# Shifted-window attention: values in the keys' bank, projection ahead of the keys, and y turned behind the value sums

## The diff under test

Values go to `ps_qk`, while queries, the projection and the turned y go to `ps_vy`. In a unit's first half TensorE's order becomes transposes, scores, projection, keys, value sums, turn (it was transposes, projection, scores, value sums, turn, keys). In the second half it becomes transposes, scores, values, queries, value sums (queries came before values). GpSimd subtracts the maximum before it multiplies in both halves. VectorE adds the bias, finishes y, takes the maximum and then the row sum in the first half; it evicts y at the start of the second. ScalarE squares y in the second half and evicts values before queries.

```diff
@@ TensorE, row
                         transpose(i, n, DENSE if early or (last and k >= 2) else 0)
-                        if h == 0 and not start:
-                            if not (last and k >= 2):
-                                pe.wait_ge(s_qk, 2 * (ua + 2) + 1)
-                            project(ua - 1, (k - 1) % KU)
...
                         if h == 0:
-                            attend(h, n, ua, k % 2)
                             if not start:
...
+                                project(ua - 1, (k - 1) % KU)
+                            if not (last and k >= 2):
                                 pe.wait_ge(s_v, ua + 1)
-                                turn(ua - 1)
...
                                 keys(ua + 2, k % 2, (k + 2) % KU)
                         else:
+                            if not (last and k == KU - 1):
+                                pe.wait_ge(s_qk, 2 * (ua + 3) if not (last and k >= 2) else 2 * UNITS * (b + 1))
+                                val(ua + 1, (k + 1) % KU)
                             if not (last and k >= 1):
+                                if not start:
+                                    pe.wait_ge(s_y, ua)
                                 queries(ua + 3, (k + 1) % 2, (k + 3) % KU)
...
-                            attend(h, n, ua, k % 2)
+                        attend(h, n, ua, k % 2)
+                        if h == 0 and not start:
+                            turn(ua - 1)
@@ GpSimd, row
-                        if h == 1 and left >= AHEAD:
+                        if left >= AHEAD:
                             sub_max(i + AHEAD, n + AHEAD)
...
                             mult(i + AHEAD - 1, n + AHEAD - 1)
-                        if h == 0 and left >= AHEAD:
-                            sub_max(i + AHEAD, n + AHEAD)
@@ ScalarE, row
                         evac_pt(n)
+                        if h == 1 and not start:
+                            square(b, r if k > 0 else r - 1, (k - 1) % KU)
...
+                            if not (last and k == KU - 1):
+                                evac_v(ua + 1, (k + 1) % 2)
                             if not (last and k >= 1):
                                 evac_q(ua + 3, (k + 1) % 2)
-                            if not (last and k == KU - 1):
-                                evac_v(ua + 1, (k + 1) % 2)
@@ VectorE, row
+                        if h == 1 and not start:
...
+                            evac_y(b, r if k > 0 else r - 1, (k - 1) % KU)
                         if left >= AHEAD:
                             add_bias(ahead, n + AHEAD, edge, int(bottom))
...
                         if h == 0 and not start:
...
+                            finish_y(b, r if k > 0 else r - 1, (k - 1) % KU)
                         if left >= AHEAD:
                             row_max(ahead, n + AHEAD)
...
-                        if h == 1 and left >= AHEAD - 1:
+                        if left >= AHEAD - 1:
                             row_sum(i + AHEAD - 1, n + AHEAD - 1)
                             invert(i + AHEAD - 1, n + AHEAD - 1)
```

More of the change, by code:

```diff
@@ L485, in gn_square, with evac_q @@
                 nc.scalar.activation(gch[:], means, ACT.Square).then_inc(s_gnsqd, 1)
-            def evac_q(ua, i, bank=ps_qk):
+            def evac_q(ua, i, bank=ps_vy):
                 act.wait_ge(s_qkmm, 2 * ua + 1)
@@ L500, in evac_k, with evac_v @@
                 last.then_inc(s_qk, 1)
-            def evac_v(ua, i):
+            def evac_v(ua, i, bank=ps_qk):
                 act.wait_ge(s_vmm, ua + 1)
                 for a in range(2):
-                    src = ps_vy[N * a:N * (a + 1), 0:UW * VH].rearrange("k (w d) -> k w d", d=HD)
+                    src = bank[N * a:N * (a + 1), 0:UW * VH].rearrange("k (w d) -> k w d", d=HD)
                     dst = v[i][N * a:N * (a + 1), :, :].rearrange("k w (j a d) -> k (w j) a d", a=2, d=HD)
@@ L548, in row @@
                         if h == 0:
-                            if not start:
-                                square(b, r if k > 0 else r - 1, (k - 1) % KU)
                             if not (last and k >= 2):
@@ L569, in head @@
                 square(b - 1, ROWS - 1, KU - 1)
+                evac_v(ua + 1, 1)
+                evac_pt(2 * ua + 1)
                 moments_sqrt(b - 1)
-                evac_pt(2 * ua + 1)
                 evac_k(ua + 2, 0)
+                mean_rows(b - 1)
+                evac_ot(ua, 0)
                 evac_q(ua + 3, 1)
-                mean_rows(b - 1)
-                evac_v(ua + 1, 1)
-                evac_ot(ua, 0)
                 exp(3, 2 * ua + 3)
@@ L685, in _ @@
             for i in range(2):
-                evac_q(i, i)
+                evac_q(i, i, ps_qk)
                 evac_k(i, i)
                 if i == 0:
-                    evac_v(0, 0)
+                    evac_v(0, 0, ps_vy)
             for i in range(AHEAD - 1):
                 exp(i, i)
-            evac_q(2, 0)
+            evac_q(2, 0, ps_qk)
             sample(0, False)
@@ L801, in invert, with finish_y @@
                 nc.vector.reciprocal(rc[i % 4][:], sm[i % 2][:]).then_inc(s_rec, 1)
-            def finish_y(b, r, k, bank=ps_qk):
+            def finish_y(b, r, k, bank=ps_vy):
                 dve.wait_ge(s_ymm, UNITS * b + KU * r + k + 1)
@@ L838, in row @@
                             evac_y(b, 0, 0)
[L839 to L846, removed]
+                        if h == 1 and not start:
+                            if isinstance(r, int) and (r, k) == (1, 1):
+                                for j in range(1, BY // 2):
+                                    wait_past(dve, s_out[j], 32 * b)
+                            evac_y(b, r if k > 0 else r - 1, (k - 1) % KU)
                         if left >= AHEAD:
@@ L851, in row @@
                         if h == 0 and not start:
[L852 to L855, removed]
+                            if k0 == 2 and i == 4:
+                                dve.wait_ge(s_sqr, UNITS * b + 1)
+                            if last and k >= 2:
+                                dve.wait_ge(s_sqr, ua - 1)
+                            finish_y(b, r if k > 0 else r - 1, (k - 1) % KU)
                         if left >= AHEAD:
@@ L885, in attention @@
                 if last:
+                    dve.wait_ge(s_sqr, UNITS * (b + 1) - 1)
                     finish_y(b, ROWS - 1, KU - 1)
@@ L904, in conv_setup @@
                     finish_y(b, ROWS - 1, KU - 1)
-                    row_sum(2, n + 2)
-                    invert(2, n + 2)
+                    add_bias(3, n + 3, False, 0)
                 dve.wait_ge(s_sqr, UNITS * (b + 1))
@@ L910, in conv_setup @@
                 ts(gst2[:, 12:14], gst2[:, 0:2], 1.0 / (H * W), None, ALU.mult).then_inc(s_mcol, 1)
-                if not final:
-                    add_bias(3, n + 3, False, 0)
                 evac_y(b, ROWS - 1, KU - 1)
                 dve.wait_ge(s_grp2, b + 1)
-                group_variance(link, gst2, ps_o[0:C, 0:2] if final else ps_qk[0:C, 0:2], s_var2)
+                group_variance(link, gst2, ps_o[0:C, 0:2] if final else ps_s[0:C, 1, 0:2], s_var2)
                 if not final:
+                    row_sum(2, n + 2)
+                    invert(2, n + 2)
                     row_max(3, n + 3)
@@ L1027, in y_constant, with queries @@
                 mm(ps_vy[:, 0:C], qkvb[:, 2:3].broadcast_to([C, P]), wp[0:C, :], start=False, stop=True).then_inc(s_yrmm, 1)
-            def queries(ua, i, k, bank=ps_qk):
+            def queries(ua, i, k, bank=ps_vy):
                 pe.wait_ge(s_xn, ua + 1)
@@ L1036, in keys, with val @@
                 mm(ps_qk[0:C, :], wqkv[:, C:2 * C], xn[k], start=True, stop=True).then_inc(s_qkmm, 1)
-            def val(ua, k):
+            def val(ua, k, bank=ps_qk):
                 for wi in range(UW):
                     for a in range(2):
-                        last = mm(ps_vy[N * a:N * (a + 1), VH * wi:VH * (wi + 1)], xn[k][:, N * wi:N * (wi + 1)],
+                        last = mm(bank[N * a:N * (a + 1), VH * wi:VH * (wi + 1)], xn[k][:, N * wi:N * (wi + 1)],
                                   wqkv[:, 2 * C + VH * a:2 * C + VH * (a + 1)], start=True, stop=True)
@@ L1081, in attend, with project @@
                 last.then_inc(s_pv, 1)
-            def project(ua, k, bank=ps_qk):
+            def project(ua, k, bank=ps_vy):
                 pe.wait_ge(s_ot, ua + 1)
@@ L1107, in row @@
                         transpose(i, n, DENSE if early or (last and k >= 2) else 0)
-                        if h == 0 and not start:
-                            if not (last and k >= 2):
-                                pe.wait_ge(s_qk, 2 * (ua + 2) + 1)
-                            project(ua - 1, (k - 1) % KU)
+                        if k0 == 2 and i == 4:
+                            pe.wait_ge(s_qk, 2 * (ua + 2) + 1)
                         if not (last and i + AHEAD >= 2 * KU):
@@ L1120, in row @@
                         if h == 0:
```

(49 more changed lines are left out.)

## The computation

```python
x = x + attention(gn(x))     # per sample of x (4, 96, 128, 128)
x = x + dynamic_conv(gn(x))  # 7x7 taps a channel, made from the sample's pooled mean
# attention, 8x8 windows, shifted by 4, 6 heads of 16:
qkv = (xw @ qkv_w.T + qkv_b).reshape(-1, N, 3, HEADS, HD).transpose(2, 0, 3, 1, 4)
q, k, v = (qkv[0], qkv[1], qkv[2])
attn = jnp.einsum('bhqd,bhkd->bhqk', q * SCALE, k) + bias[None]   # + MASK at the edges
attn = jax.nn.softmax(attn, axis=-1)
out = jnp.einsum('bhqk,bhkd->bhqd', attn, v).transpose(0, 2, 1, 3).reshape(-1, N, DIM)
out = out @ proj_w.T + proj_b
```

## Where the time went without the edit

| what | before |
| --- | --- |
| time, three runs | 1744.95 us (1743.49 to 1744.96) |
| profiled execution: its own time, its span | 1743.63 us, 1741.7 us |
| TensorE busy | 1428.9 us, 82% |
| VectorE busy | 1197.4 us, 69% |
| ScalarE busy | 1098.6 us, 63% |
| GpSimd busy | 890.9 us, 51% |
| mean time of VectorE's bias add, maximum, row sum | 932, 948, 945 ns |
| VectorE's `finish_y` (L806), ScalarE's query eviction (L490) | 743, 760 ns |
| TensorE's query, key and projection products | 1.10, 1.02, 1.07 us each in the timeline |
| GpSimd's `normalise` (L405), in the timeline | 0.76 us |

### Profiler output for the unedited kernel

The page is one execution under the profiler, slowest core; times in us unless marked ns, Lnnn a source line. Parts: engine busy times, 40 slices in busy tenths (PEclk is TensorE's granted clock), DMA queues, the critical chain, the costliest instruction groups (busy, mean ns, idle before and its releaser), DMA issues.

```text
span 1741.7 us, 52800 instructions
## 1 busy us (share of the span) xinstructions
PE 1428.9 (82%) x21430; PEld 905.7 (52%) x21430; DVE 1197.4 (69%) x2103; ACT 1098.6 (63%) x1920; POOL 890.9 (51%) x842
## 2 busy tenths in 40 slices
PE   5588888887988888878797888888798888888786
PEld 2255555554665555555465555555456555555455
DVE  4377788766667788767556877876665776776644
ACT  0277777766467777767446777776645777777534
POOL 0266666654106666666113766665510667667400
PEclk8599999988899999999799999998889999999998
DMA  9013322211562222211354223221146211110265
GB/s 219 5 30 83 84 71 69 57 39 39 113 188 76 65 65 69 69 40 40 88 120 152 67 78 84 73 61 39 31 106 177 75 38 37 38 37 22 50 129 170
DMA packets 95213, 134.49 MB, mean 77 GB/s; under 512 B 18808, under 2 KB 68184, under 8 KB 94168
## 3 DMA queue, kind: packets, MB, share of 16 engines
q1 hardware_dynamic: 87656, 126.85, 28.3%
q10 hardware_dynamic: 7408, 5.61, 1.5%
HBM read 78.02 MB, written 27.70 MB: 61 GB/s over the span
## 4 chain that ended last, share of the span: by engine, by line
PE 35%; ACT 17%; POOL 16%; issue 16%; DVE 8%; SPq 4%; DMA 3%; POOLq 0%; ACTq 0%; DVEq 0%
PE ps_qk L1085 8%; POOL area L389 7%; POOL area L394 5%; ACT v L508 5%; ACT area L524 4%; PE ps_t L1229 4%; POOL xn L405 3%; PE ps_s L1053 3%; PE ps_qk L1036 3%; PE ps_o L1079 3%; PE ps_qk L1032 3%; PE ps_vy L1042 2%; ACT kk L498 2%; ACT q L490 2%; PE ps_qk L1229 2%
## 5 line engine op out<-in xcount | busy, mean ns | idle before, releaser
L389 POOL TENSOR_TENSOR area<-area,mx 128x768 f32<-128x768 f32 x256 | 376.8, 1472 | 299.3 <-DVE mx L793 299.3
L394 POOL TENSOR_TENSOR area<-area,rc 128x768 f32<-128x768 f32 x256 | 376.7, 1471 | 126.0 <-DVE rc L801 119.6
L513 ACT ACTIVATE area<-area 128x768 f32<-128x768 f32 x256 | 215.2, 841 | 134.2 <-POOL area L389 134.0
L788 DVE TENSOR_TENSOR area<-ps_s,bias 128x768 f32<-128x768 f32 x256 | 238.7, 932 | 61.0 <-PE ps_s L1053 58.6
L498 ACT ACTIVATE kk<-ps_qk,qkb,qkm 96x512 f32<-96x512 f32 x256 | 184.2, 768 | 143.2 <-PE ps_qk L1036 143.2
L806 DVE SCALAR_TENSOR_TENSOR area<-xn,gst,ps_qk 96x512 f32<-96x512 f32 x125 | 92.9, 743 | 251.5 <-PE ps_qk L1085 251.5
L1053 PE MATMUL ps_s<-kk,q 32*64 32x128 f32 x6144 | 178.5, 285 | 105.3 <-ACT kk L498 102.9
L797 DVE TENSOR_REDUCE sm<-area 128x12 f32<-128x768 f32 x256 | 241.9, 945 | 11.2 <-ACT area L513 10.4
L793 DVE TENSOR_REDUCE mx<-area 128x12 f32<-128x768 f32 x256 | 242.8, 948 | 4.6
L1053 PEld LDWEIGHTS ps_s<-kk,q 32*64 32x64 f32 x6144 | 115.9, 134 | 237.2 <-issue 122.2
L1066 PE MATMUL ps_t<-idn,area 128*128 128x128 f32 x1536 | 223.6, 283 | 10.1 <-issue 6.7
(11 more groups left out here) (147 smaller groups left out, 1847.3 us busy)
## 6 DMA issues: line engine op xcount, KB each, us to landing
x<-x SPq DMA_DIRECT2D x64, 408.0 KB, 4.9
out<-x SPq DMA_DIRECT2D x60, 384.0 KB, 4.9
slab<-in_x SPq DMA_DIRECT2D x32, 576.0 KB, 7.1
chunk<-in_x SPq DMA_DIRECT2D x96, 192.0 KB, 2.4
area<-toep SPq DMA_DIRECT2D x96, 128.0 KB, 3.3
slab<-toep SPq DMA_DIRECT2D x80, 128.0 KB, 3.2
slab<-in_x SPq DMA_DIRECT2D x32, 192.0 KB, 6.3
x<-in_x SPq DMA_DIRECT2D x4, 768.0 KB, 18.9
```

The costliest lines, as they stand in the source:

```text
L389: nc.gpsimd.tensor_tensor(s[i % 4], s[i % 4], mx[i % 4][:].unsqueeze(2).broadcast_to([P, GH, N]), ALU.subtract).then_inc(s_sub, 1)
L394: nc.gpsimd.tensor_tensor(s[i % 4], s[i % 4], rc[i % 4][:].unsqueeze(2).broadcast_to([P, GH, N]), ALU.mult).then_inc(s_p, 1)
L513: nc.scalar.activation(s[i % 4], s[i % 4], ACT.Exp).then_inc(s_exp, 1)
L788: tt(s[i % 4].rearrange("p (e j a) k -> p e j (a k)", e=2, a=2), ps_s[:, :, 0:2 * P].rearrange("p j (e n) -> p e j n", e=2), term, ALU.add ...
```

## Expected

The prediction took TensorE's own 8.4 us a unit and a close ring of 8.7 us as bounds, expecting 8.9 to 9.1. Some 124 units gain about 1.0 us, passages lose a little: 1745 minus 122 gives 1623 us, range 1590 to 1670.

## Measured

Change in run time: -11.8%.

The changed kernel takes 1539.26 us (median of four runs, 1536.52 to 1542.38); the kernel before, measured beside it, takes 1744.95 us. The ratio is 0.8819, with a 95% interval of 0.8798 to 0.8841. The profiled execution has a span of 1537.8 us against 1741.7.

The account below looks back on a forecast made before the run.

Parts of the forecast that it names:

- The wait for the keys: TensorE before the scores, ended by ScalarE's key eviction: 0.84 us a unit, should go with keys ahead of value sums.
- The wait for the value sums: TensorE before the projection, ended by the value sums' eviction: 0.71 us, should nearly go with scores (0.68 us) put ahead.
- The next limit: Ring from transposes through projection, maximum and GpSimd's multiplication to transposes two groups on: 8.3 us, 8.7 with hand-overs; unit 8.9 to 9.1.
- hand-overs: Passing from one operation to the next along the ring, taken to lengthen it from 8.3 to 8.7 us.
- a margin of 0.2 to 0.4: Gap between the 8.7 us ring with hand-overs and the expected unit of 8.9 to 9.1 us.
- Which ring it is: The forecast's ring went through normalisation and multiplication and closed at the transposes two groups on, 8.3 us before hand-overs.
- The cost of the residual ahead of the maximum: On VectorE, the residual of 0.82 us now delays the maximum.
- The path that was feared for the slow side: ScalarE evicts values (0.97) and queries (0.76) late, before value sums: 10.1 us a unit, 1757 us; chance of slower 0.04.
- The passages between samples: Stretches between samples, with residual and moments later: may give back a microsecond each.

## Afterwards

### Why the prediction was right in its direction and wrong in its size

**The main cause.** An ordinary unit (three in four) went from 9.97 to 8.39 us, which is 1.58 us, and 179 of the 204 us by which the span shrank lie in the units. Three orders are each needed for it: the keys ahead of the value sums (with projection and keys in different banks), GpSimd's subtraction ahead of its multiplication, and the scores ahead of the projection. With the first undone the kernel took 1678.94 us, with the second 1742.15, with the third 1656.73.

**The wait for the keys: right.** The forecast read from the trace that TensorE waited 0.84 us a unit, ahead of the scores, for ScalarE's eviction of the keys, and that keys multiplied ahead of the value sums would cover it. The wait fell from 16.8 us to 0.5 us in 200 us of trace. With the keys alone moved back behind the turn the scores waited 0.88 us again. With a wait added that a bank shared by projection and keys would force, the kernel took 1671.45 us. The Trainium skill, "Perfetto Trace Analysis", section "Matmuls", says that independent groups of products should go through different PSUM banks so that the evacuation of one overlaps the products of the next; the trace agrees, with 1.12 us a unit lost by that one wait.

**The wait for the value sums: gone, but not by the step that was named.** The forecast took the 0.71 us a unit that the projection waited for the eviction of the value sums as a gap of TensorE, to be filled by putting the scores ahead of it. The wait fell from 14.2 us to 2.7 in 200 us. But with the projection alone put back ahead of the scores it stayed away, at most 0.1 us in an ordinary unit; and with the scores in their new place and GpSimd's order alone put back it was there again, 28.8 us in 18 waits. In the kernel before this wait was the last link of a ring through four engines. Its waits over 150 to 350 us (who waited, for whom, us in total, times, longest), and one turn of it:

```profile
DVE area L806 <- PE ps_qk L1085: 38.0, 20, 2.3
POOL area L389 <- DVE mx L793: 34.9, 40, 1.3
...
ACT area L513 <- POOL area L389: 22.4, 20, 1.4
...
PE ps_qk L1085 <- ACT area L524: 14.2, 20, 1.1
```

```profile
254.87 1.07 PE L1085 MATMUL ps_qk<-area,wp 97*96 97x512 f32 x2 [1.04 <-ACT area L524]
...
259.17 0.94 DVE L793 TENSOR_REDUCE mx<-area 128x12 f32<-128x768 f32 x1
...
260.19 1.47 POOL L389 TENSOR_TENSOR area<-area,mx 128x768 f32<-128x768 f32 x1 [0.68 <-DVE mx L793]
...
261.70 0.84 ACT L513 ACTIVATE area<-area 128x768 f32<-128x768 f32 x1 [1.06 <-POOL area L389]
```

After the projection VectorE works without a pause from the residual at 256.08 us through row sum, reciprocal, bias and the copy of y to the maximum; GpSimd's subtraction and ScalarE's exponential follow, then the evictions of queries, values and value sums back to back; and the next projection starts at 264.84, 9.97 us after the first, which is the unit. So the unit before was not TensorE's own work with two gaps that could be filled one by one. In the changed kernel the exponential no longer waits for the subtraction (22.4 us before, none now). That needs GpSimd's subtraction ahead of its multiplication, as the run with this order put back shows; what VectorE's new order, with the maximum sooner, does for it was not tried alone.

**The next limit: wrong.** The step that put the time outside the range is the length of the unit after the change. The forecast summed transposes, scores, projection, residual, maximum, subtraction, normalisation and multiplication to 8.3 us, added 0.4 us for hand-overs, and put a margin of 0.2 to 0.4 on top for which no row stood, so a unit was to take 8.9 to 9.1 us and gain 1.0. The trace has that chain at 8.16 us: the next operation on an engine starts up to 0.14 us before the printed end of the one before (the maximum starts 0.68 us after the residual, not 0.82), and this outweighs the hand-overs between engines. The margin was not there either: the ordinary unit takes 8.39 us, no more than TensorE's own order. The 124 intervals between projections gained 1.45 us on average, 179 us and not 124. That is 55 of the 84 us that the forecast missed.

**Which ring it is: wrong as well.** There is a ring, but it closes at the queries, which wait for the normalisation. It takes 8.40 us, the same as TensorE's own order. A GpSimd instruction in it made 0.63 us longer made each unit 0.63 us longer, 1631.71 us in all. One unit in four, with a longer normalisation, is already set by it: its queries wait 0.65 us for the normalisation, and it takes 9.03 us.

**The cost of the residual ahead of the maximum: covered in three units of four.** It was named as a delay of 0.82 us. Put behind the maximum, the residual makes the one unit in four shorter (8.65 us against 9.03) and the others longer (8.65 against 8.39), since the turn then waits 0.28 us for y in every unit; the kernel took 1556.87 us.

**GpSimd's order was left out of the sum.** The forecast gave the gain to TensorE alone. With GpSimd's multiplication alone put back ahead of its subtraction the kernel took 1742.15 us, so all of the gain was lost. There the exponential waits for the subtraction, and ScalarE's evictions stand behind the exponential. The path that was feared for the slow side, evictions that arrive late at the projection, is real; the subtraction ahead of the multiplication is what keeps it from happening. The forecast's 10.1 us a unit for that path lies close to the 10.11 us measured here, but by luck: it laid the delay to the order of values and queries, and with the 0.4 us of hand-overs that it used elsewhere its sum of 8.3 and 1.7 gives 10.4. The single alterations cost 1.31 us a unit (keys behind the turn), 1.12 (keys waiting for the residual), 0.90 (projection ahead of the scores) and 1.72 (multiplication ahead of the subtraction), far more together than the 1.58 us gained, so the parts are not separate gains: each is needed. What GpSimd's and VectorE's orders would bring to the kernel before without TensorE's was not tried, nor was the new order of values and queries undone.

**The passages between samples: wrong in sign.** They were to lose about a microsecond each and gained 8.4, 6.7 and 6.7 us, 22 us together; with the 3 us at both ends of the launch this is, to 2 us, the rest of the miss. Between a sample's last projection in the rows and its convolution the kernel before took 38.4 us and the changed one 29.7. The timeline of the kernel before in this stretch:

```profile
415.22 1.87 DVE L910 TENSOR_SCALAR gst<-gst 96x2 f32<-96x2 f32 x1
415.60 1.47 POOL L394 TENSOR_TENSOR area<-area,rc 128x768 f32<-128x768 f32 x1
...
417.15 0.33 PE L1183 MATMUL ps_qk<-gst,gm_w 96*96 96x2 f32 x2 [2.29 <-DVE gst L910]
...
418.89 1.95 PE L1042 MATMUL ps_vy<-wqkv,xn 96*64 96x48 f32 x32 [0.70 <-DVE x L819]
...
421.30 1.91 PE L1036 MATMUL ps_qk<-xn,wqkv 96*96 96x512 f32 x2
```

and of the changed kernel:

```profile
361.21 1.14 PE L1038 MATMUL ps_qk<-wqkv,xn 96*64 96x48 f32 x32
...
363.11 0.27 DVE L906 TENSOR_SCALAR gst<-gst 96x2 f32<-96x2 f32 x1
...
363.90 0.25 PE L1178 MATMUL ps_s<-gst,gm_w 96*96 96x2 f32 x2
...
364.01 1.08 PE L1032 MATMUL ps_qk<-xn,wqkv 96*96 96x512 f32 x2
```

Before, TensorE waited 2.29 us for the moments ahead of its transposes and 0.70 us behind them, and from 418.9 us on its products took almost twice as long, values 1.95 us against 1.14 and keys 1.91 against 1.08. Now the moments product stands behind the transposes and waits for nothing, and the products up to the third transposes, which end at 369.9 us, run at full rate; only from 373.6 us on, after a wait of 3.15 us, do they take about twice as long here too (keys 2.02 us). These passages kept their gain when GpSimd's order or the place of the keys in the rows was put back (81.65 and 83.58 us for the first passage against 90.27 before and 81.88 in the changed kernel), so it comes from their own reordering. Which part of it does this was not tried separately.

### What to carry to other kernels

Before a wait is treated as a gap to be filled, follow the chain that ends in it back through all engines: here one of two waits was the last link of a ring. When a wait behind an eviction is filled with other work, check that the filling does not share the bank that the eviction reads, and then follow the chain to its next consumer on every engine. Compute the length of a ring from start to start in the timeline, not from durations plus hand-overs. In a loop with no slack an engine that is idle a fifth of the time, as GpSimd is here, can set the time through the order of two instructions, so an order is to be judged as a whole over the engines.

### What the runs showed of the hardware that had not been expected

**A wait of 1.3 us went with half the clock in some units and not in others.** With the GpSimd instruction ahead of the normalisation made 0.63 us longer, the queries waited 1.29 us at 200 us of the trace, and the granted clock then stood at 0.65 and 0.55 in the stretches that follow. A row gives the stretch and its length, the busy time of TensorE, its weight loads, VectorE, ScalarE and GpSimd with counts, the granted clock, the busy share of the DMA engines and their GB/s:

```profile
201.00:202.90 1.90, 1.62 (x2) 0.24 (x2) 1.85 (x3) 0.37 (x1) 1.90 (x3) 0.65 0.96 207
203.00:205.20 2.20, 2.20 (x31) 1.92 (x30) 0.09 (x1) 1.37 (x2) 2.20 (x2) 0.55 0.94 235
205.30:209.00 3.70, 3.70 (x60) 2.12 (x60) 2.85 (x5) 2.68 (x4) 0.42 (x2) 1.00 0.68 184
```

Queries, value sums and transposes took 1.78, 1.08 and 1.33 us there, the level of 1.2 GHz, against 1.10, 0.65 and 0.88 at 2.4 GHz, and the unit took 11.23 us where its like takes 9.67. Of the sixteen units in which the queries waited 1.29 or 1.30 us, seven took 11.2 us with longer queries, and nine took 9.67 us with queries of 1.10 us. What tells them apart was not found. So a wait can cost more than its own length, here 1.6 us more. In the kernel before, the stretch between 419 and 427 us ran wholly at the lower level, after the waits of 2.29 and 0.70 us:

```profile
419.00:427.00 8.00, 7.38 (x65) 4.39 (x66) 2.09 (x8) 2.46 (x5) 1.47 (x1) 0.50 0.46 107
```

The Trainium skill, "TensorE: Matmul & The Clock Gate", Part 1, says that "the default state is throttled, and activity releases the throttle"; these stretches agree, at 0.50 behind the waits and 1.00 in the dense units.

**A tiny VectorE instruction took 1.87 us beside GpSimd.** In the kernel before, the scaling of the moments (96x2) started at 415.22 us and ended at 417.09, with GpSimd's multiplication, which started at 415.60 and ended at 417.07. In the next two samples it took 2.05 us and again ended within 0.03 us of such a multiplication; in the last sample, with GpSimd idle beside it, it took 0.17. In the changed kernel, where GpSimd's normalisation and no multiplication runs beside it, it takes 0.17 to 0.27 us. The cause was not isolated.
